# Unread matrix products at new places of each row, and token tiles held stationary in the expert pairs

## What was changed

The one block of 120 unread products between the last row and the pairs, with its wait for `out_ready`, becomes 100 of them right behind the shared expert's last product, with no wait. The unread product in every pair goes away. Every row gets three new blocks: 16 behind the mixer's last product, 10 behind the feed-forward's, 13 ahead of attention's first wait. In the pairs the token tile instead of `w1` is held stationary, so that the hidden values come out with slots as rows; they are turned by one more transpose. Relu moves from ScalarE to VectorE and square from VectorE to ScalarE, and TensorE works on one pair more ahead. A new signal `hT_mm` counts the new transposes.

```diff
@@ -585,7 +585,7 @@
         @block.scalar
         def _(act):
             sa = nc.scalar
-            for s in (stored, hr_ready, ys_ready):
+            for s in (stored, hq_ready, ys_ready):
                 s.free_at_first(act)
             b = 0
 
@@ -888,15 +888,15 @@
                 else:
                     finish()
 
-            def relu(i):
-                act.wait_ge(h_mm.sem, h_mm.upto(i + 1))
-                act.wait_ge(hq_ready.sem, hq_ready.upto(max(i - 1, 0)))
-                hr_ready.inc(sa.activation(hr[i % 2], pb[2 + i % 2][:, 0:P], ACT.Relu))
-
-            relu(0)
+            def square(i):
+                act.wait_ge(hT_mm.sem, hT_mm.upto(i + 1))
+                act.wait_ge(y_mm.sem, y_mm.upto(max(i - 1, 0)))
+                hq_ready.inc(sa.activation(hq[i % 2], pb[6 + i % 2][:, 0:P], ACT.Square))
+
+            square(0)
             for i in range(PAIRS):
                 if i + 1 < PAIRS:
-                    relu(i + 1)
+                    square(i + 1)
                 act.wait_ge(y_mm.sem, y_mm.upto(i + 1))
                 if i >= WB:
                     wait_added(act, i - WB)
@@ -919,7 +919,7 @@
             def transpose(out, in_, size=P):
                 return nc.tensor.transpose(out, in_, ident[0:size, 0:size])
 
-            for s in (xdT_mm, h_mm, y_mm):
+            for s in (xdT_mm, h_mm, hT_mm, y_mm):
                 s.free_at_first(pe)
             b = 0
 
@@ -1066,6 +1066,11 @@
                     last = mm(pb[5][j * 32:(j + 1) * 32, c * P:(c + 1) * P], ones[:, 0:32], g2[:, j * P:(j + 1) * P],
                               start=(g == 0 and c == 0), stop=(g == G - 1), skip_group_check=True)
                 ssq_mm.inc(last)
+
+            def stay_awake(times, bank):
+
+                for _ in range(times):
+                    mm(bank[:, :], identb[0:3 * H, :], rowsT_wide, start=True, stop=True)
 
             def mean_squares(p_):
                 at(ssq_read, p_ + 1)
@@ -1104,6 +1109,7 @@
                     if s == LAST - 1:
                         mean_squares(0)
                 mean_squares(1)
+                stay_awake(16, pb[4])
 
             def ffn():
                 for p_ in range(2):
@@ -1129,6 +1135,7 @@
                                           start=(f == 2 and part is hh), stop=(f == FT + 1 and part is hl))
                             if f == FT + 1:
                                 down_mm.inc(last)
+                stay_awake(10, pb[5])
 
             def qkv():
                 for p_ in range(2):
@@ -1222,6 +1229,7 @@
 
             def attention(coming):
                 here = b
+                stay_awake(13, pb[0])
                 at(part3, 4)
                 at(v_ones, 1)
                 for step, n in attention_steps if coming is not None else last_steps:
@@ -1297,6 +1305,7 @@
                 positions(None, 1)
                 for p_ in range(2):
                     shared_down(p_)
+                stay_awake(100, pb[3])
 
             def between(done, coming):
                 def r(part, *args):
@@ -1382,40 +1391,42 @@
                 pe.wait_ge(wm_loaded[load_group[i]].sem, loads_of[load_group[i]] * 32)
                 pe.wait_ge(xdT_ready.sem, xdT_ready.upto(i + 1))
                 pe.wait_ge(hr_ready.sem, hr_ready.upto(max(i - 1, 0)))
-                for e in range(2):
-                    for k in range(KD):
-                        last = mm(pb[2 + i % 2][:, e * CAP:(e + 1) * CAP], w1m[i][:, e, k, :], xdT[i % 2][:, k, e * CAP:(e + 1) * CAP],
-                                  start=(k == 0), stop=(k == KD - 1))
+                for k in range(KD):
+                    for e in range(2):
+                        last = mm(pb[2 + i % 2][e * CAP:(e + 1) * CAP, 0:P], xdT[i % 2][:, k, e * CAP:(e + 1) * CAP], w1m[i][:, e, k, :],
+                                  start=(k == 0), stop=(k == KD - 1), skip_group_check=True)
                 h_mm.inc(last)
 
-            def stay_awake(times):
-
-                for _ in range(times):
-                    mm(pb[7][:, :], identb[0:3 * H, :], rowsT_wide, start=True, stop=True)
-
-            pe.wait_ge(out_ready.sem, out_ready.upto(1, B - 1))
-            stay_awake(120)
+            def turn_hidden(i):
+                pe.wait_ge(hr_ready.sem, hr_ready.upto(i + 1))
+                pe.wait_ge(hq_ready.sem, hq_ready.upto(max(i - 1, 0)))
+                hT_mm.inc(transpose(pb[6 + i % 2][:, 0:P], hr[i % 2]))
+
             turn_tokens(0)
             turn_tokens(1)
             hidden(0)
+            turn_tokens(2)
+            hidden(1)
+            turn_hidden(0)
             for i in range(PAIRS):
+                if i + 3 < PAIRS:
+                    turn_tokens(i + 3)
                 if i + 2 < PAIRS:
-                    turn_tokens(i + 2)
+                    hidden(i + 2)
                 if i + 1 < PAIRS:
-                    hidden(i + 1)
+                    turn_hidden(i + 1)
                 pe.wait_ge(hq_ready.sem, hq_ready.upto(i + 1))
                 pe.wait_ge(ys_ready.sem, ys_ready.upto(max(i - 1, 0)))
                 for e in range(2):
                     last = mm(pb[4 + i % 2][e * CAP:(e + 1) * CAP, 0:D], hq[i % 2][:, e * CAP:(e + 1) * CAP], w2m[i][:, e, :],
                               start=True, stop=True)
                 y_mm.inc(last)
-                stay_awake(1)
 
 
         @block.vector
         def _(dve):
             v = nc.vector
-            for s in (xdT_ready, hq_ready, target_ready):
+            for s in (xdT_ready, hr_ready, target_ready):
                 s.free_at_first(dve)
             b = 0
 
@@ -1837,10 +1848,10 @@
                 dve.wait_ge(h_mm.sem, h_mm.upto(max(i - 1, 0)))
                 xdT_ready.inc(v.tensor_copy(xdT[i % 2].rearrange("p k s -> p (k s)"), pb[i % 2][:, 0:KD * P]))
 
-            def square(i):
-                dve.wait_ge(hr_ready.sem, hr_ready.upto(i + 1))
-                dve.wait_ge(y_mm.sem, y_mm.upto(max(i - 1, 0)))
-                hq_ready.inc(v.tensor_tensor(hq[i % 2], hr[i % 2], hr[i % 2], ALU.mult))
+            def relu(i):
+                dve.wait_ge(h_mm.sem, h_mm.upto(i + 1))
+                dve.wait_ge(hT_mm.sem, hT_mm.upto(max(i - 1, 0)))
+                hr_ready.inc(v.tensor_scalar(hr[i % 2], pb[2 + i % 2][:, 0:P], 0.0, None, ALU.max))
 
             def targets(i):
                 dve.wait_ge(xd_loaded[i % WB].sem, (i // WB + 1) * 32)
@@ -1850,12 +1861,14 @@
 
             take_tokens(0)
             take_tokens(1)
-            square(0)
+            relu(0)
+            take_tokens(2)
+            relu(1)
             for i in range(PAIRS):
+                if i + 3 < PAIRS:
+                    take_tokens(i + 3)
                 if i + 2 < PAIRS:
-                    take_tokens(i + 2)
-                if i + 1 < PAIRS:
-                    square(i + 1)
+                    relu(i + 2)
                 targets(i)
             for g in range(BLOCKS):
                 parts_ = part_sum[g]
```

More of the change, by code:

```diff
@@ L350, in build @@
         xd_loaded = [signal(f"xd_loaded{i}", 16) for i in range(WB)]
-        xdT_mm, xdT_ready, h_mm, hr_ready, hq_ready, y_mm, ys_ready, target_ready = (
-            signal(n, start=1) for n in ("xdT_mm", "xdT_ready", "h_mm", "hr_ready", "hq_ready", "y_mm", "ys_ready", "target_ready"))
+        xdT_mm, xdT_ready, h_mm, hT_mm, hr_ready, hq_ready, y_mm, ys_ready, target_ready = (
+            signal(n, start=1) for n in ("xdT_mm", "xdT_ready", "h_mm", "hT_mm", "hr_ready", "hq_ready", "y_mm", "ys_ready", "target_ready"))
         added = [signal(f"added{i}", 16, start=1) for i in range(SETS)]
```

## What the kernel has to compute

```python
x = x + mamba2_mixer(ln(x))     # 32 heads of 64, state 128, inner 2048
x = x + bitlinear_ffn(ln(x))    # ternary weights, hidden 704
x = x + attention(ln(x))        # 16 heads of 16, causal, ALiBi
x = x + moe(ln(x))              # below

h = relu2(einsum('ecd,eid->eci', xd, w1))  # relu2(h) = square(relu(h)), 64 experts, CAP = 64 slots, D = 256, I = 128
yd = einsum('eci,edi->ecd', h, w2)
y_assign = yd[e_flat, slot] * gate
routed = zeros((T, D)).at[tok].add(y_assign)
shared = relu2(x @ shared_up_w.T) @ shared_down_w.T
out = shared + routed
```

## Baseline

| what | value |
|---|---|
| time, median of 3 runs | 1583.49 us |
| profiled execution, its own time | 1580.18 us |
| span of the profiled execution | 1578.4 us |
| mean granted TensorE clock | 0.911 of full |
| TensorE busy / VectorE / ScalarE / GpSimd | 79% / 56% / 43% / 38% |
| chain that ended last: PE / DVE / issue / POOL / DMA / ACT | 57% / 11% / 9% / 8% / 6% / 6% |
| TensorE waits for `pob` (ahead of the feed-forward), 16 times | 21.8 us, longest 3.6 |
| TensorE waits for `xn` (among them ahead of q, k and v), 32 times | 42.5 us, longest 8.7 |
| TensorE waits for the stacked q and k (DMA `joint<-pool_b`), 4 times | 23.3 us, longest 13.5 |
| last scatter of GpSimd (line 1912), start and length | 1452.47, 0.96 us |
| first row of the pairs on TensorE (line 920) | 1464.68 |
| last of the 32 adding DMAs issued by GpSimd (line 2034), start | 1532.53 |

### One profiled run, no edit

How to read it: one execution, slowest core, us unless ns; L and a number is a source line. 1 busy time by engine, 2 the same in 40 slices (tenths; PEclk the granted TensorE clock), 3 DMA queues, 4 the chain that set the end, 5 groups by cost and what they waited for, 6 DMA issues and landing times.

```text
span 1578.4 us, 25411 instructions
## 1 busy us (share of the span) xinstructions
PE 1253.7 (79%) x9082; PEld 781.3 (50%) x9082; DVE 880.5 (56%) x1770; ACT 674.0 (43%) x1548; POOL 601.5 (38%) x809
## 2 busy tenths in 40 slices
PE   2799977678899977778999876888999865769970
PEld 1355554455555544554555543555555633454750
DVE  4366664445766655436766654446766753452326
ACT  2555523455544423446544332546545223431540
POOL 2254451210266731210466722210576610115660
PEclk9899997799999987889999987989999977989985
DMA  8900003700000023400100035200100438128779
GB/s 325 335 21 1 1 1 77 80 2 1 28 34 35 31 59 54 49 2 1 36 30 31 34 77 59 22 2 1 44 30 31 132 64 98 50 91 288 128 109 366
DMA packets 67148, 112.94 MB, mean 72 GB/s; under 512 B 6592, under 2 KB 47808, under 8 KB 66336
## 3 DMA queue, kind: packets, MB, share of 16 engines
q1 hardware_dynamic: 48496, 66.82, 19.4%
q0 software_dynamic: 12960, 36.12, 8.2%
q10 hardware_dynamic: 5568, 8.39, 1.5%
HBM read 58.41 MB, written 40.30 MB: 63 GB/s over the span
## 4 chain that ended last, share of the span: by engine, by line
PE 57%; DVE 11%; issue 9%; POOL 8%; DMA 6%; ACT 6%; ACTq 1%; SPq 1%; POOLq 0%; DVEq 0%
PE bank L991 13%; PE bank L1054 5%; PE bank L920 4%; DMA joint<-pool_b 3%; PE bank L1120 3%; PE bank L1033 3%; PE bank L1041 3%; PE bank L1199 3%; DVE nmax L1621 2%; PE bank L1048 2%; PE bank L1394 2%; PE bank L1141 2%; PE bank L1272 2%; PE bank L1184 2%; PE bank L1264 2%
## 5 line engine op out<-in xcount | busy, mean ns | idle before, releaser
L1918 POOL TENSOR_TENSOR joint<-joint 128x512 f32<-128x512 f32 x128 | 180.3, 1410 | 291.7 <-DVE joint L1486 291.5
L991 PE MATMUL bank<-xnT,joint 128*128 128x512 f32 x544 | 270.7, 623 | 3.1 <-ACT joint L678 1.7
L1486 DVE TENSOR_TENSOR_SCAN joint<-bank,identrep 128x512 f32<-128x512 f32 x128 | 156.2, 1221 | 140.3 <-PE bank L1019 137.8
L1473 DVE SCALAR_TENSOR_TENSOR pool_c<-bank,params,pool_c 128x511 f32<-128x511 f32 (+2 forms) x216 | 161.4, 747 | 75.1 <-ACT pool_c L639 70.0
L1621 DVE TENSOR_REDUCE nmax<-bank 128x1 f32<-128x512 f32 (+3 forms) x176 | 108.8, 639 | 112.5 <-PE bank L1161 111.4
L991 PEld LDWEIGHTS bank<-xnT,joint 128*128 128x128 f32 x544 | 100.6, 199 | 99.4 <-issue 94.6
L786 ACT ACTIVATE pool_c<-bank 128x512 f32<-128x512 f32 (+1 forms) x176 | 94.9, 553 | 89.9 <-PE bank L1186 89.7
L1054 PE MATMUL bank<-wout,pool_c 128*128 128x256 f32 x512 | 124.5, 386 | 1.2 <-DVE pool_c L1511 1.2
L664 ACT ACTIVATE pool_c<-bank 128x512 f32<-128x512 f32 x64 | 38.2, 597 | 189.5 <-PE bank L991 189.5
L678 ACT ACTIVATE joint<-bank,dt_ 128x64 f32<-128x64 f32 x512 | 111.6, 337 | 10.0 <-PE bank L920 9.9
L1912 POOL DMA_INDIRECT xslot<-xrow,slots x96 | 95.3, 992 | 35.0 <-issue 23.7
(11 more groups left out here) (277 smaller groups left out, 2532.3 us busy)
## 6 DMA issues: line engine op xcount, KB each, us to landing
joint<-pool_b SPq DMA_DIRECT2D x48, 256.0 KB, 14.2
acc<-xrow POOLq DMA_DIRECT2D x2, 3584.0 KB
xslot<-xrow POOLq DMA_DIRECT2D x1, 5136.0 KB, 20.2
pool_b<-xslot SPq DMA_DIRECT2D x64, 80.2 KB, 2.4
joint<-acc ACTq DMA_DIRECT2D x17, 256.0 KB, 15.9
joint<-in_w1m SPq DMA_DIRECT2D x16, 256.0 KB, 5.4
joint<-in_w2m SPq DMA_DIRECT2D x16, 256.0 KB, 5.6
joint<-acc SPq DMA_DIRECT2D x15, 256.0 KB, 15.5
```

The lines of the kernel that those rows point to most:

```text
L991: last = mm(bank[:, :], win[:, k, col:col + P], xnT[:, k, :], start=(k == 0), stop=(k == KD - 1))
L1473: ins = v.scalar_tensor_tensor(out=cv[:, n:L], in0=bank[:, 0:L - n], scalar=convw[:, ci, TAPS - 1 - n:TAPS - n], in1=cv[:, n:L], op0=ALU.m ...
L1486: L_ready.inc(v.tensor_tensor_scan(Lx[:, half * 4:half * 4 + 4, :].rearrange("p h i -> p (h i)"), pb[4][:, :], identrep[:, :, :].rearrange ...
L1918: M_ready.inc(p.tensor_tensor(M[u % 2][:, hs_, :], Lx[:, hs_, :], cbm[:, c * P:(c + 1) * P].unsqueeze(1).to_broadcast([P, 4, P]), ALU.mult))
```

## On the chip

About level: a run takes 0.30% more time than it did.

| | median | lowest to highest | runs |
|---|---|---|---|
| before | 1582.3 us | 1577.0 to 1589.7 | 33 |
| changed | 1587.6 us | 1584.1 to 1590.7 | 32 |

The changed kernel takes 1.0030 of the time of before, 95% interval 1.0022 to 1.0037: about 5 us slower. It lies 4.6 us above the predicted range.

A forecast was written before the change was run, and what follows sets the result against it. The prediction took GpSimd's 32 adding DMAs in a line to bound the pairs, with TensorE's waits counting in the rows. Gains of 1 + 4 + 5 = 10 us from 1583.5 gave 1574 us, range 1563 to 1583, 8 times in 10.

The forecast's parts named there:

- The end gains 5 us: From the last row to the kernel's end: 4 us net for starting the pairs sooner plus 1 us for fewer stalls.
- an earlier first pair: Start of the pairs: 100 unread products end 5.5 us earlier, less some 1.5 us for extra work; net 4 us.
- stalls that go away: In the pairs: 1 us allowed as gain, with nearly nothing else from TensorE's shorter pair reaching the end.
- GpSimd bounds the pairs, so a shorter TensorE pair gives nearly nothing: In the pairs: GpSimd's adding DMAs, 1.85 us each, 32 in a line, stay, so TensorE's savings hardly reach the end.
- The unread products fall into waits and cost little: In the rows: 16 products take 3.5 us, 10 take 2.2 us against a wait of 2.19, at little cost.
- 5 us come back from the clock in the rows: In the rows: a third of the half-speed clock's cost returns, about 1.3 us a row, 5 us in four rows.
- The feared fall of the clock in the pairs: In the pairs: idling halves TensorE's clock, 32 pairs add some 30 us, near 1604 us; slower by over 0.3%: 0.09.

## Review

### Why the prediction was wrong

The main cause of the slowdown is the block of 13 unread products ahead of each attention. With it the changed kernel takes 1587.6 us (1586.2 in a second series), without it 1571.1, and with 6 products in its place 1573.7, against 1582.3 before.

- **"The end gains 5 us": right.** The sum had 4 us for an earlier first pair and 1 us for stalls that go away. With none of the blocks in the rows, so with the end's part alone, the kernel took 1577.0 us, 5.0 us less than before. The split of that was right too: in the changed kernel's trace GpSimd's first adding DMA comes 4.1 us sooner behind the last scatter, and the 32 of them take 1.2 us less. Moving the end's block alone in the old kernel gave 6.6 us, with the first adding DMA 5.6 us sooner and 0.9 us less for the 32; the new order of the pairs starts it 1.5 us later again.
- **"GpSimd bounds the pairs, so a shorter TensorE pair gives nearly nothing": right.** TensorE's pair fell from 1.96 to 1.79 us, but the 32 adding DMAs, most of them 1.85 us apart, took 61.2 us in a line where with the old pairs and the moved block they took 61.5.
- **"The unread products fall into waits and cost little": this is the step that failed.** The prediction priced the 16 and the 10 and never the 13. In three of four rows the wait there, for the stacked q and k, was 3.1 to 3.6 us, and the clock was at its half level, so the 13 last some 5.5 us and not 2.8. The scores start 1.4 to 2.3 us late in each of these rows, and in the four rows together the stretch ahead of the scores is 6.0 us longer with 13 than with 6. This late start is in all three traces with the 13 in those rows, but it is the smaller part of the cost: the clock rises sooner behind the block, and 35 us into attention only some 3 of the 6 us are left.
- **"5 us come back from the clock in the rows": wrong in sign, and the larger part of the miss.** The prediction looked at the clock only at the products right behind the blocks and put the rest of the row at nothing. With the three blocks the clock was at its half level for 10 us in the middle of every attention, 17 in the third row's. From the value products to the router's logits the four rows take 15 us more with 13 than with 6, and some 12 of them arise behind the point where the late starts are down to 3 us: 8 in the first three rows and 4 in the last, whose scores are not late. Other stages gave 2.4 us back, which leaves the 12.6 us between the two traces' spans. That the fall comes with the block is shown for the first row: all three traces with the 13 there have it, 10.2 us long, and none of the six others, with 6 or none. In the later rows falls come without the 13 too. Before the change the second row's attention had one of 10.2 us and took 91.1 us, more than the 88.4 after it.
- **The blocks of 16 and 10** behind mixer and feed-forward are not the cause by themselves: with them and no 13 the kernel took 1571.1 us, without any block 1577.0, with intervals that just overlap. Beside the 13 they seem to cost instead (1581.0 us with the 13 alone, 1586.2 with all three, again with intervals that just overlap). What they gain alone did not come the way that was predicted, in the products that follow them. The q and k products of the last row took 9.30 us with the clock partly at its low level, 9.08 before: amid the sparse transposes behind the ten products the clock fell again. From the mixer's last product to the value products, the four rows took 178.9 to 183.1 us in five traces with the 16 and 10 and 180.5 to 183.5 in four without: the means are 1.7 us apart, and not 5. What does differ is the second row's attention, 87.3 to 88.8 us with the 16 and 10 and no 13, 91.0 to 91.1 without any block, three traces each.
- **The feared fall of the clock in the pairs**, for want of their unread product, did not come: the granted clock was 1.00 up to 1532 us, when TensorE's last pair was done.

The Trainium skill ("TensorE: Matmul & The Clock Gate", "Part 1: The HAM clock gate (the "warmup" mystery)") gives 426.7 ns from start to start for products of 512 columns at the low clock and 215.7 at the high one. The trace agrees: 427 ns between most products of the block of 13 in the first row, 424 on average, and 216 ns in the block of 100. The same section says that the number of products that meet the low clock as a kernel starts varies from run to run of one kernel. No run here shows that, but the clock does vary between runs of one kernel. The 7 to 12 runs of one kernel spread over 8 to 14 us, and in six of these seven kernels the longer runs tend to have the lower mean clock: with the 13 alone 1578.7 us at 0.911 and 1590.6 at 0.901. Whether the clock makes that spread is not shown.

What stays open: why the clock falls again 44 us behind a block of 13 in the first row and not behind one of 6, why the 13 cost 4 us alone and 15 us beside the other two, and so what sets the larger part of the block's cost. What TensorE did just ahead of the first row's fall does not tell the kernels apart: from 331.0 to 337.8 us it was busy 5.36 us before the change and after it. The fall comes with the 13 there, but in the rows with a short wait no run takes the delay and the activity apart.

### What to carry to other kernels

Price a block of unread products at the clock that holds where it will run, which here was the low one in three rows of four, and against the shortest wait of all the places that it goes to: 13 at 424 ns did not fit a wait of 3.15 us, six did, and going from 13 to six moved the kernel by 12.5 us, less by the starts that were no longer late than by the clock further on. So look at the clock in the whole row and not only right behind the block. Take such blocks in one at a time, since their prices don't add: 13 cost 4 us alone and 15 beside two others. And take a fall of the clock as a block's doing only where several traces with and without it agree: one of 10.2 us in the second row looked like the change's and had been there before. A rise of the mean granted clock (0.911 to 0.915 here) proves nothing: here it came with 5 us more, since unread products can raise it and take time too.

### What the hardware showed that I had not expected

A block of 5.5 us went with a fall of the clock 44 us later: with 13 products ahead of the first row's attention the granted clock was 0.57 from 336 to 348 us, with 6 or none it was 1.00. Behind the block the clock also rose sooner, and most of the delay was made up there: the scores started 2.3 us late, and 35 us later 0.9 us were left. Behind the feed-forward, holding the clock up for a while made it fall later, for a shorter time (6.8 us instead of 10.2), and still gained nothing: behind the ten products three of four groups of transposes took 0.44 instead of 0.69 us, and the long products that follow lost about as much as before (9.30 us, before 9.08). Ahead of and in the mixer a spell of 3.4 us at the half clock cost 1.8 us: from one row's router logits to the end of the next row's mixer it was 193.0, 194.8 and 196.5 us with no, one and two of them.
